# Moving eight units of a shared expert from the final sum into the second routing

**Profile.** The page is one execution under the profiler, slowest core; times in us unless marked ns, Lnnn a source line. Parts: engine busy times, 40 slices in busy tenths (PEclk is TensorE's granted clock), DMA queues, the critical chain, the costliest instruction groups (busy, mean ns, idle before and its releaser), DMA issues. The chain is left out here.

```text
span 1628.9 us, 28769 instructions
## 1 busy us (share of the span) xinstructions
PE 1404.3 (86%) x7582; PEld 1066.2 (65%) x7583; DVE 851.2 (52%) x2251; ACT 522.8 (32%) x1082; POOL 649.3 (40%) x809
## 2 busy tenths in 40 slices
PE   7968999997779999999995688778699999979960
PEld 4645777774337888888883566634478888854540
DVE  4854888876832233222323677599723333325543
ACT  1544555554513222222221222221033333311100
POOL 1222444433512111111104666333265555517776
PEclk9988999997659999999997877788789999989995
DMA  2216111111103111111114834211165555755553
GB/s 85 65 47 275 50 50 56 58 52 38 38 2 108 52 48 51 48 52 52 52 39 152 275 123 125 85 62 33 45 230 161 162 161 162 144 126 168 165 151 116
DMA packets 106241, 161.43 MB, mean 99 GB/s; under 512 B 16067, under 2 KB 86340, under 8 KB 103878
## 3 DMA queue, kind: packets, MB, share of 16 engines
q1 hardware_dynamic: 81654, 92.84, 16.7%
q0 software_dynamic: 20352, 55.60, 13.1%
q10 hardware_dynamic: 4176, 12.27, 2.3%
HBM read 107.70 MB, written 52.96 MB: 99 GB/s over the span
## 5 line engine op out<-in xcount | busy, mean ns | idle before, releaser
L1860 POOL DMA_INDIRECT m_xg<-t_xn,token x160 | 151.3, 946 | 103.7 <-PE psum L1952 70.3
L1964 PE MATMUL psum<-gu,m_xT 128*128 x640 | 154.5, 385 | 0.0
L2024 POOL DMA_INDIRECT su_yg<-t_y,slot x128 | 123.7, 966 | 71.3 <-issue 33.5
L1216 POOL DMA_INDIRECT m_xg<-t_xn,token x54 | 51.3, 950 | 242.0 <-PE psum L1303 206.2
L1338 PE MATMUL psum<-w,m_hT 128*128 x576 | 136.3, 380 | 0.8 <-ACT m_hT L1257 0.8
L1276 DVE TENSOR_TENSOR m_h<-psum,m_h 128x512 f32<-128x512 f32 x72 | 49.8, 692 | 163.7 <-ACT m_h L1251 163.7
L1964 PEld LDWEIGHTS psum<-gu,m_xT 128*128 128x128 f32 x640 | 117.9, 194 | 13.0
L1317 PE MATMUL psum<-w,m_xT_high 128*128 x288 | 120.7, 419 | 0.0
L1923 DVE TENSOR_TENSOR m_h<-psum,m_sg 128x256 f32<-128x256 f32 x80 | 34.0, 425 | 160.3 <-ACT m_sg L1902 160.3
L1317 PE MATMUL psum<-w_low,m_xT_high 128*128 x288 | 114.3, 397 | 0.0
L1317 PE MATMUL psum<-w,m_xT_low 128*128 x288 | 114.0, 396 | 0.0
(11 more groups left out here) (277 smaller groups left out, 3076.3 us busy)
## 6 DMA issues: line engine op xcount, KB each, us to landing
t_y<-m_y SPq DMA_DIRECT2D x80, 256.0 KB, 2.2
w<-in_w SPq DMA_DIRECT2D x8, 1024.0 KB
t_x<-at_x SPq DMA_DIRECT2D x64, 128.0 KB, 1.9
gu<-in_gu ACTq DMA_DIRECT2D x8, 1024.0 KB
t_y<-top_v SPq DMA_DIRECT2D x36, 128.0 KB, 1.7
t_y<-top_i SPq DMA_DIRECT2D x36, 128.0 KB, 1.7
w<-in_x SPq DMA_DIRECT2D x16, 256.0 KB
at_x_in<-in_x SPq DMA_DIRECT2D x32, 128.0 KB, 2.1
```

What stands on the lines that cost most here:

```text
L1860: pool.indirect_dma_start(out=xg[p][:, k * D:(k + 1) * D], out_offset=None, in_=g.xn4, in_offset=bass.IndirectOffsetOnAxis(ap=g.token[:, a ...
L1964: last = pe.matmul(ps_gu[p][:, k * 2 * M1:(k + 1) * 2 * M1], xT[p][:, at:at + P], g.gu[:, bass.ds(ex[k] * (DC * 2 * M1) + c * 2 * M1, 2 * ...
L2024: pool.indirect_dma_start(out=yg[p][k][:, :], out_offset=None, in_=g.y1, in_offset=bass.IndirectOffsetOnAxis(ap=g.slot[:, at:at + 1], axis ...
```

**Timings so far.**

- measured time: 1632.71 us (1630.39 to 1634.25)
- profiled execution: 1630.66 us, its span 1628.9 us
- busy: PE, VectorE, ScalarE, GpSimd: 86%, 52%, 32%, 40%
- mean granted TensorE clock: 0.901
- gathers of the sum (L2024): 128, 123.7 us busy, 966 ns each
- gate products of the shared expert (L1645, sg_w): 128, 67.1 us busy
- down products of the shared expert (L1655): 256, 67.7 us busy

**Reference program.**

```python
x = x + _L0_xattn_ref(_layernorm(x), ...)
x = x + _L0_ffn_ref(_layernorm(x), ...)          # 8 experts, top 2
x = x + _L1_xattn_ref(_layernorm(x), ...)
x = x + _L1_ffn_ref(_layernorm(x), ...)          # 32 experts, top 4, and a shared expert

def _L1_ffn_ref(x, router_w, router_bias, gate_w, up_w, down_w, sgate_w, sup_w, sdown_w):
    logits = flat @ router_w.T + router_bias
    topk_scores, topk_idx = top_k(softmax(logits), 4)
    topk_scores = topk_scores / clip(topk_scores.sum(-1), 1e-12)
    ...
    out = (sel * topk_scores[:, :, None]).sum(axis=1)
    out = out + silu(flat @ sgate_w.T) * (flat @ sup_w.T) @ sdown_w.T
```

**Modification.** Five blocks instead of three run in the routing, so 20 units instead of 12; three blocks, 12 units, stay in the sum. The sum reads 20 tiles of shared rows back from memory instead of 12 and keeps 12 in the core instead of 20. TensorE opens the table behind unit 9 instead of 7, and takes the products behind the units 10 to 17 instead of 8 to 15; it closes the table behind its last unit, now number 24 instead of 16.

```diff
-SHARED_FIRST = 3
+SHARED_FIRST = 5
...
-        U, COUNTS, TAB, PER = sh.units, 3, 8, 16
+        U, COUNTS, TAB, PER = sh.units, 3, 10, 16
```

**After the run.** The changed kernel takes 1663.9 us, the median of 8 runs (1659.61 to 1666.47); the kernel before took 1631.55 us beside it. The ratio is 1.02 (95% interval 1.0183 to 1.0217). A second comparison gave 1660.65 against 1631.47 us, ratio 1.0177 (1.0159 to 1.0195). So the change costs 29 to 32 us. The profiled execution's span is 1660.6 us, 31.7 us more than before.

A forecast was written before the change was run, and what follows sets the result against it. The prediction took GpSimd's gathers to bound the sum, and VectorE's one-hots and TensorE's in-order queue the second routing. 5.5 + 21 = 26.5 us later, less about 2.5 us, gave +24 us: 1657 us, range 1648 to 1665.

The forecast's parts named there:

- The sum gives nothing back: In the final sum: GpSimd's 128 gathers at 1.25 us each set the pace, so taking eight units away gains 0 us.
- The strongest other outcome: In the sum: TensorE's units pace it, 40 us vanish against 24 added, about 1617 us; faster by over 0.2% had chance 0.05.
- The table opens later: In the routing: units 8 and 9 now precede the table, 10 us against a 4.6 us wait, about 5.5 us later.
- The table stage stays as long: In the routing's table stage: eight steps of 7.4 us each take 59 us, about what the stage took before.
- 2.5 us back from a better clock: TensorE stands still less and keeps its granted clock nearer 1.00, which takes about 2.5 us off the added time.
- 21 us behind the last product: End of the routing: units 18 and 19 at 5.0 us each and four more down products at 2.7 us, 21 us.

**Why the kernel became slower, and where the prediction was right and wrong.**

The prediction was 1657 us with a range of 1648 to 1665; the kernel took 1663.9 us against 1631.55 before, and 1660.65 against 1631.47 in a second comparison. The direction was right, and so was the main mechanism, work that stands unhidden at the end of the routing. The cost was forecast at 24 us and measured at 29 to 32: the work at the end was priced 5 us too low, and some 4 us of added stops in the table stage, which used up what the better clock gave back, had no term.

**The main cause.** The eight units moved from a stage in which TensorE had time to spare into one that waits for them. In the routing the shared expert's last units and rows now come behind the last product of the token table, when VectorE has nothing to do. From that product to the first gather of the experts it was 6.5 us before and is 32.7 us now, 26.2 of the 32.6 us that the routing grew by between the shared expert's first matmul and that gather. With the down products and rows of the last four tiles left out, the kernel took 1646.31 us where the changed one took 1660.65 beside it: these four steps alone are worth 14.3 us. VectorE's row in the waits of the changed kernel, 1175 to 1210 us, says the same (waited for, us in total, times, longest):

```profile
DVE token L958 <- PE psum L868: 22.0, 1, 22.0
```

Before the change the same wait was 0.8 us. The two whole units in front of those last steps have no run of their own; with two more such units put behind the table, the stretch grew from 32.7 to 42.3 us.

**The sum gives nothing back: right.** It was forecast at 0 us, since GpSimd's gathers at 1.25 us each pace it whether TensorE is busy or not. With eight units taken out of the sum alone the kernel took 1630.41 us against 1629.4 (ratio 0.9993 to 1.0024), and the gathers took 161.8 us against 161.4. The strongest other outcome, 40 us gained there, fell with it. Two stages showed a busy TensorE; only in one did anything wait for it last.

**The table opens later: right.** 5.5 us were forecast (two units of 5.0 us less the 4.6 us that TensorE had waited there), 5.3 us were measured. With the table put back two units the kernel took 1668.72 us: TensorE's wait of 4.6 us comes back and the two units only move behind the table.

**The table stage stays as long: right in length, with a cost in it that the prediction didn't see.** 59 us were forecast for its eight steps and 61.6 us measured, after 60.5 before. The prediction took a step of 7.4 us from the rows of three earlier steps and named VectorE's one-hots and TensorE's queue as what binds it. In the trace the step is 7.8 us and is VectorE's: sixteen pairs of one-hot operations at 0.39 us make 6.3 us, and for each GpSimd operation VectorE stands still. Both stops of one step in the kernel after:

```profile
1149.99 1.28 POOL L1687 TENSOR_TENSOR sh_h<-sh_sg,sh_up 128x512 f32<-128x512 f32 x1 [5.64 <-ACT sh_up L1672]
1150.06 1.26 DVE L946 TENSOR_SCALAR r_at_lo<-iota,r_lo 128x128 f16<-128x128 f16 x1
1151.24 0.31 DVE L948 TENSOR_SCALAR r_at_hi<-iota,r_hi,tokval 128x160 f16<-128x160 f16 x1
1151.41 0.72 POOL L1695 TENSOR_TENSOR sh_xs<-sh_x,sh_y 128x256 f32<-128x256 f32 x1
1151.47 0.71 DVE L946 TENSOR_SCALAR r_at_lo<-iota,r_lo 128x128 f16<-128x128 f16 x1
```

An operation of 0.24 us takes 1.26 and 0.71 us and ends with GpSimd's. That adds 1.0 + 0.5 us, and 6.3 + 1.5 is the 7.8. With GpSimd's product left out the step fell to 6.8 us and the kernel took 1652.9 us. The Trainium skill, SBUF — State Buffer, section "SBUF: two separate sides", describes an exclusive lock: VectorE and GpSimd share one pair of ports, and whichever of a GpSimd operation or a VectorE operation of a mode that needs both ports starts first holds it for the whole instruction. The trace agrees in how the stops end: every one-hot operation that was held up in this stage of the kernel after ended 0.04 to 0.06 us behind the GpSimd operation beside it, and none is merely slower by a share. In who starts first it doesn't always agree: at 1126.27 us a one-hot operation's record begins 0.09 us before GpSimd's and still ends behind it.

Before the change only four of the stage's eight steps held a unit, and with it a GpSimd product; now all eight do. Leaving out all eight products made the stage 7.5 us shorter (54.1 us instead of 61.6), so an estimate from that run for four more is 3.7 us. The prediction had no term for them. The stage grew by only 1.1 us because something was given back.

**2.5 us back from a better clock: near what the trace shows, but hidden by the four added products.** The prediction gave no row for the size of this term. The granted clock did what was forecast: 1.00 in every 10 us from 1080 to 1200 us, where before it fell as low as 0.66 between 1160 and 1170. It counts only where VectorE waits for TensorE. VectorE's ring holds 16 pairs; when it is full, VectorE waits until TensorE has done its unit and takes the first pair. VectorE's waits for TensorE in the stage, two before:

```profile
1116.42 1.17 DVE L946 TENSOR_SCALAR r_at_lo<-iota,r_lo 128x128 f16<-128x128 f16 x1 [1.69 <-PE psum L856]
1133.18 0.25 DVE L946 TENSOR_SCALAR r_at_lo<-iota,r_lo 128x128 f16<-128x128 f16 x1 [1.12 <-PE psum L856]
```

and one after:

```profile
1121.20 0.26 DVE L946 TENSOR_SCALAR r_at_lo<-iota,r_lo 128x128 f16<-128x128 f16 x1 [2.29 <-PE psum L856]
```

Windows of the kernel before (length, busy time of TensorE, its weight loads, VectorE, ScalarE, GpSimd, granted clock, DMA share, GB/s): the gate products ahead of each of the two waits, and the end of the stage.

```profile
1108.85:1112.34 3.49, 3.49 (x5) 1.43 (x5) 3.49 (x19) 0.00 (x0) 0.00 (x0) 0.50 0.03 9
1125.90:1128.82 2.92, 2.92 (x6) 1.14 (x7) 2.92 (x16) 0.00 (x0) 0.00 (x0) 0.60 0.00 1
1142.00:1169.00 27.00, 22.39 (x97) 14.63 (x96) 26.96 (x128) 1.53 (x4) 2.97 (x4) 0.75 0.14 42
```

The gate products of the first window took 3.70 us at a clock of 0.50, those at the same place in the kernel after 1.92 us at 1.00. From the opening of the table to the end of VectorE's first wait it was 7.9 us before (1108.50 to 1116.42) and is 5.8 us now (1115.36 to 1121.20), 2.1 us less, and the second wait of 1.1 us is gone: 3.2 us given back. From there to the last product VectorE's one-hot operations were held up by GpSimd for 6.9 us before and 11.3 us after, 4.4 us more. Together that is +1.2 us, where the stage grew by 1.1. The run with the table put back bears it out: with eight products as in the changed kernel, but two slow groups of gate products (3.28 and 3.58 us, at 0.56 and 0.51), its stage took 64.0 us instead of 61.6. No run changed the clock alone. At the end of the stage before, from 1142 to 1169 us, the clock was 0.75 and VectorE still busy for 26.96 of 27.00 us: there TensorE's slowness cost nothing.

**21 us behind the last product: the mis-sized term, 26.2 us.** This step of the prediction said: behind the last product come two whole units at 5.0 us and four more down products at 2.7 us, and the first gather follows as before. TensorE's part came out so. The two whole units took 10.5 us (1176.78 to 1187.30 us), and the down products followed each other at 2.53 us. From the end of the last product to the end of the last down product it was 1.8 us before and is 23.0 us now, 21.2 more. What was missed are the other 5.0 us. The rows left GpSimd at 3.4 us, because SyncE's program puts the residual load of a tile behind the store of the tile before. SyncE's queue in the kernel after:

```profile
1192.69 0.34 SPq L1726 DMA_DIRECT2D t_xs<-sh_xs  x1
1193.08 0.43 SPq L1718 DMA_DIRECT2D sh_x<-t_x  x1
1196.04 0.34 SPq L1726 DMA_DIRECT2D t_xs<-sh_xs  x1
1196.43 0.43 SPq L1718 DMA_DIRECT2D sh_x<-t_x  x1
```

In GpSimd's timeline the last rows start at 1195.29, 1198.65, 1202.07 and 1205.46 us. The load issued at 1193.08 us serves the row at 1195.29, whose store goes out at 1196.04, and only then the next load. TensorE's last down product ended at 1199.96 us, the last row started at 1205.46: 5.5 us, while before the last row started 0.5 us behind TensorE's end. With the loads two tiles ahead the rows came at 2.53 us and the first gather 4.9 us earlier; the kernel then took 1658.95 us, a ratio of 1.0194 (1.0173 to 1.0215), which the changed kernel's 1.02 and 1.0177 don't tell it apart from. Before the change this chain was hidden, since the steps of the table stage, 5.0 us and more, are longer than its 3.4 us.

**What to carry to other kernels.**

Filler work moved between stages is free only where something else ends last: count, in the stage that receives it, what will stand behind the last piece of the other engines' work, and in the stage that loses it, what paces it without the filler. Price a tail by the slowest chain through all engines and queues that each item passes, the load that is issued behind a store included, not by the engine that does most of the work: a chain of 3.4 us is invisible under steps of 5 to 8 us and sets the pace as soon as they end. What a slow or fast clock of one engine is worth is read from where the others wait for it: here TensorE at half its clock cost 2 us in front of a full ring and nothing where VectorE was busy throughout.

**What the runs showed of the hardware.**

VectorE's one-hot operation of 0.24 us (f16 in and out) took 1.26 us when GpSimd's f32 product of 1.28 us had begun 0.07 us before it, and 0.71 us beside GpSimd's sum of 0.72 us. In the table stage that is 1.5 us in each step of 7.8 us. The Trainium skill, GPSIMD Engine Reference, Specifications, names GpSimd's SBUF interfaces as shared with VectorE; the measured stops agree.

Behind the 4.6 us in which TensorE waited for the table to open, the next four gate instructions took 3.70 us before, at a granted clock of 0.50, and 3.28 us in the run with the table put back, at 0.56, against 1.92 us at 1.00 in the changed kernel, which has no such wait. In the changed kernel the clock stayed at 1.00, the 2.4 GHz level, for 120 us on end, with TensorE busy for 7.91 to 10.00 of every 10 us. The same two runs show a second fall 16 to 17 us later (0.60 from 1125.90 us, 0.51 from 1123.07 us), behind waits of 0.65 us and less; no run shows what set it off.
